# Latent attention of a Flamingo block: queries, projections and values by column strips, probabilities scaled on GpSimd

## The diff under test

Queries: two matmuls of 128 columns and four of 32 columns, each in its own column strip, replace two of 96, two of 32 and one of 128. Reduced: two of 64 columns and one of 128 replace three of 128; a fold of keys has two matmuls in place of three (256 columns in place of 384), and 64 KB less weights are loaded for a pair. Values: the values are now the stationary side, four matmuls of 64 columns and 128 moving, so the result lands transposed; the context stage is gone, as is the column of ones. The exponentials add up their rows, VectorE inverts the sums, and GpSimd multiplies the probabilities by them one step later. All copies of transposed probabilities are VectorE's, in one bank in place of two. The rotary product with the sine is two instructions in place of four. The pipeline is one step longer, with one order for all steps, and expert weights are split in steps 1 to 10. (The layout of weights on the host follows and is left out.)

```diff
-LCUT = P - LHALF
-CW = DC + 1
-FOLDW = (("wqr", FCH * P), ("wkr", P), ("wkckv", 2 * DC), ("wo", 2 * D))
+LREST = LHALF - DC
+KEYW = 2 * P
+FOLDW = (("wqr", KEYW), ("wkr", P), ("wkckv", 2 * DC), ("wo", 2 * D))
...
-    lo, hi = (a[:, n * LHALF:(n + 1) * LHALF].reshape((LQ,) + a.shape[2:]) for n in range(2))
-    return np.stack([lo[:P], hi[:P], np.concatenate([lo[P:], hi[P:]])])
+    lo, hi = (a[:, n * LHALF:(n + 1) * LHALF] for n in range(2))
+    own = [np.concatenate([lo[j, :DC], hi[j, :DC]]) for j in range(2)]
+    return np.stack([*own, np.concatenate([lo[0, DC:], lo[1, DC:], hi[0, DC:], hi[1, DC:]])])
...
-LAG = {"heads": 0, "queries": 0, "reduced": 1, "scores": 2, "turned": 3, "values": 4, "context": 5, "output": 6}
+LAG = {"heads": 0, "queries": 1, "reduced": 2, "scores": 3, "sums": 3, "scaled": 4, "turned": 5, "values": 6, "output": 7}
 C_STEPS = HP + max(LAG.values())
-PE_ORDER = (("heads", "turned", "context", "scores", "values", "queries", "output", "reduced"),
-            ("heads", "turned", "context", "scores", "queries", "reduced", "values", "output"),
-            ("turned", "scores", "reduced", "values", "output", "context"),
-            ("scores", "turned", "context", "output", "values"),
-            ("turned", "output", "values", "context"),
-            ("values", "output", "context"),
-            ("context", "output"))
-ACT_ORDER = (("heads", "turned", "context", "scores", "reduced"),
-             ("heads", "turned", "context", "scores", "reduced"),
-             ("turned", "reduced", "scores", "context"))
-DVE_ORDER = (("turned", "scores", "values", "queries"),
-             ("turned", "scores", "queries", "values"),
-             ("scores", "turned", "values"))
-SPLIT_STEPS = (*range(0, 6), *range(HP + 1, HP + 5))
+PE_ORDER = ("heads", "turned", "scores", "queries", "output", "values", "reduced")
+ACT_ORDER = ("heads", "split", "scores", "values", "reduced")
+POOL_ORDER = ("scaled", "queries")
+DVE_ORDER = ("turned", "scores", "queries", "sums")
+SPLIT_STEPS = range(1, 2 * AHEAD + 1)
...
-            for p in range(HP):
+            def add_turned(p):
                 if p < HP - 1:
                     g.wait_ge(lq_turned, p + 1)
                     nc.gpsimd.tensor_tensor(own_cos[p % 2][:], own_cos[p % 2][:], partner_sin[p % 2][:], ALU.add
                                             ).then_inc(roped, 1)
-                if p >= 2:
-                    low_of_half(p - 2)
-            for n in range(HP - 2, 2 * AHEAD):
-                low_of_half(n)
+            def scale_probs(p):
+                g.wait_ge(linv_ready, p + 1)
+                for j in range(2):
+                    h = 2 * p + j
+                    last = nc.gpsimd.tensor_scalar(probs[p % 4][:, j], probs[p % 4][:, j], linv[:, h:h + 1], 0.0,
+                                                   ALU.mult, ALU.add)
+                last.then_inc(lscaled, 1)
+            stages_pool = {"queries": add_turned, "scaled": scale_probs}
+            for i in range(C_STEPS):
+                for stage, p in in_order(POOL_ORDER, i):
+                    stages_pool[stage](p)
+                if 2 <= i < 2 + 2 * AHEAD:
+                    low_of_half(i - 2)
...
-                    last = nc.scalar.activation(probs[p % 4][:, j], bank[j][:, 0:T], ACT.Exp, bias=lneg[:, h:h + 1])
+                    last = nc.scalar.activation(probs[p % 4][:, j], bank[j][:, 0:T], ACT.Exp, bias=lneg[:, h:h + 1],
+                                                accum_out=lsum[:, h:h + 1])
                 last.then_inc(lexp_done, 1)
...
-            def evacuate_lpT(p):
-                act.wait_ge(lpT_ready, p + 1)
-                if p >= 4:
-                    act.wait_ge(lpv_done, p - 3)
-                nc.scalar.copy(probsT[p % 4].rearrange("p j k t -> p (j k t)"), bank[5]).then_inc(lpT_act, 1)
...
-                act.wait_ge(ctxT_ready, p + 1)
+                act.wait_ge(lpv_done, p + 1)
                 if p >= 2:
                     act.wait_ge(lout_done, p - 1)
-                nc.scalar.copy(ctxT[p % 2][:], bank[context_bank(p)][:, P:2 * P]).then_inc(ctxT_sb, 1)
+                nc.scalar.copy(ctxT[p % 2][:], bank[5][:, 0:P]).then_inc(ctxT_sb, 1)
...
-                if 4 <= q < 7:
+                if 5 <= q < 7:
...
-                for f in range(FCH):
+                for f in range(KEYW // P):
...
-                at = 0
-                for f, j, lo, hi in ((0, 0, 0, LHALF), (1, 0, 0, LHALF), (0, 1, LHALF, P), (1, 1, LHALF, P), (2, 1, 0, P)):
-                    last = nc.tensor.matmul(bank[2][lo:hi, f * P:(f + 1) * P], w[:, at:at + hi - lo], q[:, j],
+                for j in range(2):
+                    nc.tensor.matmul(bank[2][:, j * P:(j + 1) * P], w[:, j * P:(j + 1) * P], q[:, j], start=True, stop=True)
+                for c in range(4):
+                    rows = slice(c * LREST, (c + 1) * LREST)
+                    last = nc.tensor.matmul(bank[2][rows, 2 * P:3 * P], w[:, 2 * P + c * LREST:2 * P + (c + 1) * LREST], q[:, c % 2],
                                             start=True, stop=True)
-                    at += hi - lo
                 last.then_inc(lq_ready, 1)
...
-                if p >= 1:
+                else:
                     pe.wait_ge(q_pair_sb, p)
-                for f in range(FCH):
-                    last = nc.tensor.matmul(bank[6][:, 0:P], qk[:, p, f * P:(f + 1) * P],
-                                            own_cos[p % 2][:, f], start=(f == 0), stop=(f == FCH - 1))
-                last.then_inc(qr_ready, 1)
+                for j in range(2):
+                    nc.tensor.matmul(bank[6][j * DC:(j + 1) * DC, 0:P], qk[:, p, j * DC:(j + 1) * DC], own_cos[p % 2][:, j],
+                                     start=True, stop=False, skip_group_check=True)
+                nc.tensor.matmul(bank[6][:, 0:P], qk[:, p, P:2 * P], own_cos[p % 2][:, 2], start=False, stop=True,
+                                 skip_group_check=True).then_inc(qr_ready, 1)
...
-                pe.wait_ge(lexp_done, p + 1)
-                if p >= 2:
-                    pe.wait_ge((lpT_dve, lpT_act)[p % 2], evacuated(p - 2))
-                dst = bank[4 + p % 2].rearrange("p (j k t) -> p j k t", j=2, k=KT)
+                pe.wait_ge(lscaled, p + 1)
+                if p >= 1:
+                    pe.wait_ge(lpT_sb, p)
+                dst = bank[4].rearrange("p (j k t) -> p j k t", j=2, k=KT)
                 for j in range(2):
                     for k in range(KT):
                         last = nc.tensor.transpose(dst[:, j, k], probs[p % 4][:, j, k * P:(k + 1) * P], ident)
                 last.then_inc(lpT_ready, 1)
             def values_c(p):
-                pe.wait_ge((lpT_dve, lpT_act)[p % 2], evacuated(p))
-                pe.wait_ge(heads_sb, min(p + 1 + LAG["values"] - LAG["heads"], HP))
-                if p == HP - 3:
-                    pe.wait_ge(lq_turned, HP)
-                elif p >= 1:
-                    pe.wait_ge(ctx_ready, p if p < HP - 2 else p - 1)
-                for j in range(2):
-                    at = j * CW
-                    for k in range(KT):
-                        last = nc.tensor.matmul(bank[values_bank(p)][:, at:at + CW], probsT[p % 4][:, j, k], kv_r[:, k, DC:],
-                                                start=(k == 0), stop=(k == KT - 1))
+                pe.wait_ge(lpT_sb, p + 1)
+                if p >= 1:
+                    pe.wait_ge(ctxT_sb, p)
+                for k in range(KT):
+                    for j in range(2):
+                        last = nc.tensor.matmul(bank[5][j * DC:(j + 1) * DC, 0:P], kv_r[:, k, 0:DC], probsT[p % 4][:, j, k],
+                                                start=(k == 0), stop=(k == KT - 1), skip_group_check=True)
                 last.then_inc(lpv_done, 1)
-            def turn_context(p):
-                pe.wait_ge(ctx_ready, p + 1)
-                pe.wait_ge(q_pair_sb, HP if p + LAG["context"] >= HP else p + LAG["context"] - LAG["reduced"])
-                if 1 <= p < HP - 1:
-                    pe.wait_ge(ctxT_sb, p)
-                nc.tensor.transpose(bank[context_bank(p)][:, P:2 * P],
-                                    ctx_c[p % 2][:].rearrange("p j d -> p (j d)"), ident).then_inc(ctxT_ready, 1)
...
-                for f in range(2):
-                    nc.vector.tensor_tensor(partner[:, 1 - f], src[:, f], sinq[:, f], ALU.mult)
                 low, high = slice(0, P // 2), slice(P // 2, P)
-                nc.vector.tensor_tensor(partner[high, 2], src[low, 2], sinq[low, 2], ALU.mult)
-                nc.vector.tensor_tensor(partner[low, 2], src[high, 2], sinq[high, 2], ALU.mult).then_inc(lq_turned, 1)
+                nc.vector.tensor_tensor(partner[high], src[low], sinq[low], ALU.mult)
+                nc.vector.tensor_tensor(partner[low], src[high], sinq[high], ALU.mult).then_inc(lq_turned, 1)
...
+            def invert_sums(p):
+                dve.wait_ge(lexp_done, p + 1)
```

(115 more changed lines are left out.)

## What the kernel has to compute

```python
q_hk = (hidden_q @ Wq.T).reshape(B, S, 16, 128)              # heads
q_big = rope(einsum('bshk,hkq->bshq', q_hk, w_kc_q))         # 192 per head
kv_r = rope(kv_c)                                            # 64 per key, 256 keys
q_r = einsum('bshq,hqr->bhsr', q_big, W_qr)
k_r = einsum('bld,hdr->bhlr', kv_r, W_kr)
attn = softmax(einsum('bhsr,bhlr->bhsl', q_r, k_r))
ctx_c = einsum('bhsl,bld->bhsd', attn, kv_r)
ctx = einsum('bhsd,hkd->bhsk', ctx_c, w_kc_kv)
x = x + tanh(g) * (ctx.reshape(B, S, 2048) @ Wo.T)
```

## Baseline

| what | us |
|---|---|
| median of 3 runs (lowest, highest) | 145.09 (144.61, 146.73) |
| profiled execution / its span | 143.34 / 141.2 |
| busy in the span: TensorE, VectorE, ScalarE, GpSimd | 129.6, 87.5, 81.1, 34.0 |
| share of TensorE in the chain that ended last | 85% |
| first queries on TensorE after the opening wait / end of the last output (latent attention) | 50.47 / 93.36 |
| busy TensorE in each 5 us from 55 to 90 | 5.00 |
| VectorE, mean of one: maxima, copy of 128x512, product 128x384 | 0.69, 0.69, 0.56 |
| GpSimd, mean of one: sum of 128x384, low part of 128x256 | 0.995, 0.726 |

### One profiled run, no edit

One profiled execution on the slowest core, in us unless ns is written; L12 is line 12 of the kernel. 1 busy time (PEld: TensorE's weight loads), 2 busy tenths in 40 slices (PEclk: granted clock), 3 DMA queues, 4 the chain that ended last, 5 costly groups with the idle time before them and its releaser, 6 DMA issues.

```text
span 141.2 us, 2655 instructions; the slowest of 8 cores (140.6 to 141.2 us)
## 1 busy us (share of the span) xinstructions
PE 129.6 (92%) x909; PEld 97.2 (69%) x912; DVE 87.5 (62%) x230; ACT 81.1 (57%) x180; POOL 34.0 (24%) x59
## 2 busy tenths in 40 slices
PE   6987699998797879999999999997999999999992
PEld 2344487764375667788788788846778888888881
DVE  0767865789976145665555664345648787887621
ACT  4436996684868215555362435597477776767330
POOL 4380001504900022652651900690000000000000
PEclk9999999999999999999999999999999999999999
DMA  6799999999999999999999810000000000000001
GB/s 119 192 309 311 326 339 327 330 317 329 321 362 309 356 339 329 317 339 339 320 331 342 291 46 0 5 0 0 0 0 2 0 5 0 0 0 0 0 0 37
DMA packets 6476, 25.74 MB, mean 182 GB/s; under 512 B 1088, under 2 KB 1600, under 8 KB 6208
## 3 DMA queue, kind: packets, MB, share of 16 engines
q1 hardware_dynamic: 6048, 25.35, 54.9%
q10 hardware_dynamic: 416, 0.23, 0.8%
HBM read 25.45 MB, written 0.13 MB: 181 GB/s over the span
## 4 chain that ended last, share of the span: by engine, by line
PE 85%; DVE 9%; ACT 3%; issue 2%; POOL 0%; DVEq 0%; POOLq 0%
PE pair_bank L1128 16%; PE pair_bank L1153 10%; PE pair_bank L1003 9%; PE pair_bank L828 6%; PE pair_bank L1064 5%; PE pair_bank L991 5%; PE pair_bank L783 4%; PE pair_bank L1024 4%; PE pair_bank L1038 4%; PE pair_bank L1082 3%; PE pair_bank L888 3%; PE pair_bank L1142 3%; PE pair_bank L1048 3%; PE pair_bank L792 2%; PE pair_bank L868 2%; PE pair_bank L857 2%
## 5 line engine op out<-in xcount | busy, mean ns | idle before, releaser
L1003 PE MATMUL pair_bank<-q_heads,query_raw 128*96 128x128 f32 (+2 forms) x80 | 13.0, 291 | 1.4 <-DVE partner_sin L1340 0.9
L828 PE MATMUL pair_bank<-filler 128*128 128x512 bf16 x44 | 12.8, 437 | 1.6 <-POOL filler L472 1.3
L548 POOL TENSOR_TENSOR own_cos<-own_cos,partner_sin 128x384 f32<-128x384 f32 x7 | 7.0, 995 | 26.8 <-DVE partner_sin L1340 26.8
L1003 PEld LDWEIGHTS pair_bank<-q_heads,query_raw 128*96 128x96 f32 (+2 forms) x80 | 8.9, 146 | 5.5 <-issue 2.2
L1406 DVE TENSOR_TENSOR act_u<-silu,pair_bank 128x256 f32<-128x256 f32 x16 | 6.7, 422 | 9.4 <-ACT silu L754 9.4
L567 ACT ACT_TABLE_LOAD x8 | 10.3, 1283 | 1.9 <-issue 1.8
L1335 DVE TENSOR_TENSOR own_cos<-pair_bank,c_sb 128x384 f32<-128x384 f32 x8 | 4.5, 558 | 10.4 <-PE pair_bank L1003 10.4
L686 ACT ACTIVATE probs_all<-pair_bank,lneg 128x256 f32<-128x256 f32 x16 | 6.7, 472 | 7.2 <-DVE lneg L1348 7.2
L754 ACT ACTIVATE silu<-pair_bank 128x256 f32<-128x256 f32 (+1 forms) x17 | 6.2, 373 | 7.7 <-PE pair_bank L1128 7.7
L828 PEld LDWEIGHTS pair_bank<-filler 128*128 128x128 bf16 x47 | 4.9, 109 | 8.3 <-issue 3.9
L386 POOL TENSOR_TENSOR own_low<-own_quads,w_high 128x256 fp32r<-128x256 f32 x12 | 8.4, 726 | 8.6 <-ACT w_high L726 8.6
(11 more groups left out here) (226 smaller groups left out, 316.5 us busy)
## 6 DMA issues: line engine op xcount, KB each, us to landing
fold_raw<-fold_w SPq DMA_DIRECT2D x8, 576.0 KB, 16.2
fold_raw<-experts SPq DMA_DIRECT2D x6, 768.0 KB, 25.7
query_raw<-query_w SPq DMA_DIRECT2D x8, 448.0 KB, 19.5
own_quads<-experts SPq DMA_DIRECT2D x4, 768.0 KB, 19.7
query_raw<-experts SPq DMA_DIRECT2D x4, 768.0 KB, 15.2
w_raw<-w SPq DMA_DIRECT2D x2, 1024.0 KB, 10.6
w_raw<-experts SPq DMA_DIRECT2D x2, 768.0 KB, 19.9
par<-params SPq DMA_DIRECT2D x1, 640.0 KB, 21.9
```

Of the source, the lines that this page charges most:

```text
L548: nc.gpsimd.tensor_tensor(own_cos[p % 2][:], own_cos[p % 2][:], partner_sin[p % 2][:], ALU.add).then_inc(roped, 1)
L828: nc.tensor.matmul(free_bank, filler[:, 0:P], filler[:], start=True, stop=True)
L1003: last = nc.tensor.matmul(bank[2][lo:hi, f * P:(f + 1) * P], w[:, at:at + hi - lo], q[:, j], start=True, stop=True)
```

## Expected

TensorE's round in the latent attention sets the pace: about 10.5 us saved, perhaps 1 from folds, against 1 to 2 at the start and 1 to 2 at the end; 8 us off, 137.0 us (133.5 to 141.5).

## Timing with the edit

New time over old: 0.9543, so faster.

The changed kernel took 137.62 us (median of 4 runs, 136.81 to 138.54) against 144.85 us for the kernel before in the same runs: a ratio of 0.9543, 95% interval 0.9494 to 0.9593, 7.2 us less by these medians and 6.6 by the ratio. The profiled execution took 136.81 us (143.34 before, 6.5 us more) with a span of 135.0 us; the granted TensorE clock was 1.000 on the slowest core. Ratios leave out the clearly slower executions of a kernel, but two of the four counted here for the changed one (138.40 and 138.54 us) still had one core at a granted clock of 0.988 while the other two took 136.81 and 136.84, so differences of under 2 us are better read from the length of the latent attention in the traces.

What follows compares the result with a forecast made beforehand.

Steps and rivals of the forecast that it cites:

- Strips run at once: Latent attention's queries and values on TensorE: strips overlap, four of 32 columns cost 0.23 us, two of 64 about 0.3.
- The saving of TensorE: TensorE's round in latent attention: queries, reduced and values cheaper, context gone; 1.4 us a round, about 10.5 us over eight pairs.
- The losses: Start, one more step and a stall before the second queries: 1 to 2 us; last pair's chain: 1 to 2 us.
- GpSimd and VectorE near the round but under it: Each latent attention round: GpSimd 3.4 us and VectorE 3.3, under a new TensorE round of 4.2; neither binds.
- The fear that each transposed pair waits for GpSimd: Latent attention: every turned stage waits for GpSimd, a round stays at 5.5 us, the longer pipeline adds two: 146 us.
- Fold matmuls, 1 us: Folds on TensorE: eight matmuls less give perhaps 1 us where TensorE was full.

## Afterwards

### Why the prediction was right, and which of its terms were not

**The main cause.** The latent attention got faster because TensorE does less in queries and values, and TensorE sets its pace before and after: it worked 46.51 of the 47.93 us before and 40.26 of 42.82 after. With the old queries alone put back the kernel took 141.09 us, with the old values alone 141.76, with both 144.94, against 137.62 with the change and 143.7 to 144.9 before. The latent attention, 42.82 us with the change, took 47.08, 47.06 and 50.70 with these three. Of TensorE's 6.25 us that went, queries are 3.86, values 2.59 and the context's transposes 1.63; heads, turned and output grew by 1.75 together. The rest of the change (the new order with one step more, the inverse sums, the lighter folds, the move of work to GpSimd) gains nothing on balance: with queries and values both put back the kernel was 0.7% slower than the kernel before, and its latent attention 2.77 us longer. That kernel has yet another step for the context, so how much of the 2.77 is the rest of the change stays open.

**Strips run at once: right.** The prediction took four strips of 32 columns as one matmul (0.23 us) and two of 64 as 0.30, so 0.60 for the values. The values measured 0.59 a round, and their records start in pairs 7 ns apart, each pair 0.10 to 0.15 us after the one before. The page "TensorEngine Tiling (Array Packing)" of the Trainium skill says under Tiling Modes that tiles operate independently and can execute loads and matmuls in parallel; this trace agrees.

**The saving of TensorE: 3 to 4 us too large.** The step that failed is the sum "queries then fall from 1.44 to 0.68, reduced from 0.67 to 0.52", which with values and context gives 1.4 us a round (1.46 by its terms) and about 10.5 in all. TensorE's work fell by 6.25 us against the kernel before, and by 7.65 against the kernel with old queries and old values put back (40.26 against 47.91). The sum priced strips next to strips, as the first attention has them, and the change put them between whole-array matmuls; it also left the output's price as it was. Measured: queries 1.00, reduced 0.64, and an output that stands between two groups of strips 0.63 in place of 0.43. Those three are 0.32, 0.12 and 0.20 us too much, together 0.64, which is what the round fell short by: it lost 0.83 us (5.65 to 4.82) where 1.46 was forecast.

The cost is that of changing the shape in which the array is used. With one whole matmul in place of the four strips, queries and output together cost 1.29 us in place of 1.63, though four strips at once and one whole matmul are about the same 0.22 us of work: 0.34 us for a way in and out. It shows in the starts of TensorE's records, in us, with | where the shape changes:

```
queries before (96 columns | 32 | whole):     74.257 74.366 | 74.569 74.702 74.811 74.920 | 75.123
queries after (whole | 32 columns | output):  69.180 69.291 | 69.496 ... 69.650 | 69.852
```

Single records of one shape start 0.11 us apart (the second of the 32 columns 0.13), and across a change 0.20. The old queries had two such changes in the trace of the kernel before, so the price could have been read there. A full round had four of them before (into and out of the scores' row strips, and these two) and has six now. The page "TensorEngine Tiling (Array Packing)" of the Trainium skill says under Tiling Modes, too, that changing the tiling mode drains TensorE. The gaps are in line with that; the trace has no row for the drain itself.

**The losses: set at 2 to 4 us, not settled.** The prediction took this much off the gain for the start and the end. TensorE's idle time in the stage rose by 1.14 us only, from 1.42 to 2.56: 0.9 at the last outputs, which wait for ScalarE's copies of the context, and 0.2 for GpSimd at the first scaled pair. With old queries and values put back, what is left of the change cost 2.77 us of the stage, idle time and work together, but with one more step, as said above. The forecast took 8 us off in all, which leaves 3.5 us of losses beside 10.5 for the saving and 1 for the folds, more than either figure. So two errors of opposite sign met, and that 137.0 us lies so close to the measured 137.62 is partly luck.

**GpSimd and VectorE near the round but under it: right.** In the full round of 4.82 us GpSimd was busy 3.44 us and VectorE 3.77, where 3.4 and 3.3 were forecast. GpSimd's products took 0.480 us each, 0.5 expected, and the kernel without them took 137.12 us. The fear that each transposed pair waits for GpSimd came true once, at 59.70 us, for 0.2 us of TensorE's time.

**Fold matmuls, 1 us: about right.** The first heads start 0.84 us sooner, at 44.57 in place of 45.41. Whether that is the fewer matmuls or the 64 KB less to load for a pair, no run separates.

### What to carry to other kernels

Price strips with what stands next to them: count the changes between whole-array and strip shapes in the program's order, step by step, and charge each, since the way in and out (0.34 us here) can cost more than the strips themselves (0.22). When TensorE is the whole chain, undo single stages and then all of them. Here the parts nearly add up (3.5 and 4.1 against 7.3 us), so the two stages are the gain. Then compare the kernel with all of them undone with the kernel before: where it is slower, as here by 0.7%, what is left of the change costs something, and that is the next thing to look at. And read effects of 1 us from a stage's length in the trace: in the changed kernel it agreed within 0.02 us over the cores.

### What the runs showed of the hardware that was not expected

- Strips overlapped even where neighbours in the program share a strip. With the four matmuls of the values sorted by head, so that neighbours lie in the same strip, their eight records still started in pairs, 13 ns apart, and the kernel took 137.56 us against 137.62.
- Each change of shape on TensorE moved the next record's start by 0.20 us, from whole to 32-column strips, back, and from 32-column to 64-column strips alike, where records of one shape and 128 moving columns then follow each other at 0.11 us.
- A float32 matmul with 64 moving columns and full weights was hardly cheaper than one with 128. With the values the old way round, eight such records (four matmuls) took 0.84 us, and the heads' eight with 128 columns 0.89; within either group records start 0.11 us apart.
- A group's price in the chain moves to its neighbours: the output, unchanged, cost 0.63 us between strips and 0.43 behind a whole matmul.
- Adding up the rows in the exponential brings an instruction of its own on ScalarE, 16 of them at 0.197 us, 3.1 us in all. In a full round ScalarE was busy 2.44 of 4.82 us and off the path. At the end one such read is in the chain (81.33 to 81.53 us), just before a copy that TensorE's output waits for; no run shows what it costs there:

```profile
L675 ACT ACTIVATION_READ_ACCUMULATOR probs_all<-pair_bank,lneg 128x1 f32 x16 | 3.1, 197 | 0.0
```
